# First graph layer on Trainium2: the rank-one terms and the row term as one nine-row product, with VectorE's work put in another order

## The diff under test

The rank-one term and the row term of both batches of a pair are written as one product with nine rows. The left factors (si high, a one, si low for the two batches and so on) are written into `fac_n` when the products V are copied, turned by three transposes into `fac_t`; the right factors come from `other_factor` (an identity product that brings in the bias, and one product per batch that brings in both column sums and the weighted row) and are split by ScalarE and VectorE. `relation_mix`, `input_sums`, `mixes` and `sums` go away, and the residual is added by VectorE in place of the row (`relation_add`). GpSimd adds the weighted inputs down to one block (pair 0) or two blocks (the other pairs) instead of four. The orders on TensorE and VectorE change: five row blocks, not two, may stand in the ring before the first is completed, the weighted inputs are asked for after four row blocks, and VectorE does the additions of several row blocks before their statistics and ahead of maxima. Two maxima move into the square stage; the weights of the last layer are loaded and made later.

```diff
-        MAXIMA_BEFORE = 4 * NB - 2
+        MAXIMA_BEFORE = 4 * NB - 4
+        PARTS = (1, 2, 2, 2)
-            def input_sums(p):
-                b = bank("mix", p)
-                pe.wait_ge(freed["a"], order[place["x", p, S - 1, 1]])
-                for s in range(S):
-                    for half in range(2):
-                        last = nc.tensor.matmul(ring[:, b, s * D:(s + 1) * D],
-                                                x_sum[:, s, half:half + 1].to_broadcast([P, P]), w0[:, 0:D],
-                                                start=(half == 0), stop=(half == 1))
+            def turn_factors(p):
+                pe.wait_ge(freed["d"], order[place["v", p, S - 1, 2]])
+                if p > 0:
+                    pe.wait_ge(fac_done, p)
+                for g in range(3):
+                    n = min(3, NB - 3 * g) * 32
+                    last = nc.tensor.transpose(att[0:n, 2, g * P:(g + 1) * P],
+                                               fac_plain[:, 3 * g * 32:3 * g * 32 + n], ident[:])
+                last.then_inc(fac_turned, 1)
             def weighted_inputs(p):
-                    for n in range(4):
+                    for n in range(PARTS[p]):
                         last = nc.tensor.matmul(att[:, 0, s:s + 1], weighted(p)[:, s, n, :], h_ext[:, 0, 0, D:D + 1],
...
-            def weighted_sums(p):
-                pe.wait_ge(u_copied, p + 1)
+            def other_factor(p):
+                pe.wait_ge(bias_made, 1)
+                if p > 0:
+                    pe.wait_ge(rhs_done, p)
+                to = att[0:PLACES, 1, 0:S * D].rearrange("p (s d) -> p s d", s=S)
+                nc.tensor.matmul(to, ident[:, 0:PLACES], bias0[:].unsqueeze(1).broadcast_to([P, S, D]),
+                                 start=True, stop=False, skip_group_check=True)
+                pe.wait_ge(lhs_made, p + 1)
                 for s in range(S):
-                    last = nc.tensor.matmul(att[:, 1, s * D:(s + 1) * D],
-                                            u_sb[:, s:s + 1].to_broadcast([P, P]), w0[:, 0:D], start=True, stop=True)
+                    last = nc.tensor.matmul(to[:, s, :], lhs[:, s, :, :].rearrange("p g c -> p (g c)"), w0[:, 0:D],
+                                            start=False, stop=True, skip_group_check=True)
-            def relation_mix(p, ib):
-                for s in range(S):
-                    last = nc.tensor.matmul(ring[:, b, s * D:(s + 1) * D], x_t0(p)[:, s, ib * P:(ib + 1) * P],
-                                            mix[:, s, :], start=False, stop=(s == S - 1))
+            def rank_one(p, ib):
+                if ib == 0:
+                    pe.wait_ge(fac_done, p + 1)
+                    pe.wait_ge(rhs_done, p + 1)
+                rows = slice(32 * (ib % 3), 32 * (ib % 3) + RANKS)
+                ready(nc.tensor.matmul(ring[:, b, 0:S * D], fac_t[rows, ib // 3, :], rhs_r[rows, :],
+                                       start=False, stop=True), "row", p, ib)
             for p in range(1, PAIRS):
                 values(p)
-                input_sums(p)
                 if p > 1:
                     turn_dst(S * p - S - 1)
-                for ib in range(0, 6, 2):
+                for ib in range(4):
                     relation_hop(p, ib)
-                    relation_hop(p, ib + 1)
-                    if ib == 2:
-                        weighted_inputs(p)
-                    relation_mix(p, ib)
-                    relation_mix(p, ib + 1)
-                    if ib == 2:
-                        weighted_sums(p)
+                weighted_inputs(p)
+                turn_factors(p)
+                other_factor(p)
+                relation_hop(p, 4)
+                for ib in range(5):
+                    rank_one(p, ib)
                 if p == PAIRS - 1:
                     turn_shift(1)
                 turn(p - 1, 0)
+                relation_hop(p, 5)
                 relation_hop(p, 6)
-                relation_mix(p, 6)
+                rank_one(p, 5)
+                rank_one(p, 6)
...
             def value_high(p, batches=range(S)):       # ScalarE
+                        nc.scalar.activation(fac_nr[:, b0:b0 + n, s:s + 7:6],
+                                             v_view(u % RING, n)[:, :, D:D + 1].broadcast_to([P, n, 2]), ACT.Copy)
                         nc.scalar.activation(v_hi[:, b0:b0 + n, s, :], v_view(u % RING, n)[:, :, 0:D], ACT.Copy,
                                              scale=w_r[:, 0:1]).then_inc(v_hi_done, 1)
+            def copy_factors(p):
+                act.wait_ge(fac_turned, p + 1)
+                nc.scalar.activation(fac_t[:, 0:2, :], att[0:PLACES, 2, 0:2 * P].rearrange("p (g c) -> p g c", g=2), ACT.Copy)
+                nc.scalar.activation(fac_t[0:64, 2, :], att[0:64, 2, 2 * P:3 * P], ACT.Copy).then_inc(fac_done, 1)
+            def rhs_high(p):
+                act.wait_ge(sum_ready, p + 1)
+                nc.scalar.activation(rhs_r, att[0:PLACES, 1, 0:S * D], ACT.Copy).then_inc(rhs_hi_done, 1)
...
+            def row_factors(p):                        # VectorE
+                dve.wait_ge(u_ready, p + 1)
+                for s in range(S):
+                    last = nc.vector.scalar_tensor_tensor(
+                        out=lhs_rows[:, s, :, :, 2], in0=lhs_rows[:, s, :, :, s], scalar=gb[:, 0:1],
+                        in1=att[:, 0, s:s + 1].unsqueeze(1).broadcast_to([P, 3, 3]), op0=ALU.mult, op1=ALU.add)
+                last.then_inc(lhs_made, 1)
+            def other_factor(p):
+                dve.wait_ge(rhs_hi_done, p + 1)
+                nc.vector.scalar_tensor_tensor(out=rhs_r, in0=rhs, scalar=flags[0:PLACES, 1:2],
+                                               in1=att[0:PLACES, 1, 0:S * D], op0=ALU.mult, op1=ALU.add).then_inc(rhs_done, 1)
+            def relation_add(p, ib):
                 nc.vector.tensor_tensor(pair_of(p)[:, ib, :, :], ring[:, u % RING, 0:S * D].rearrange("p (s d) -> p s d", s=S),
-                                        row[:], ALU.add).then_inc(freed["d"], 1)
+                                        pair_of(p)[:, ib, :, :], ALU.add).then_inc(freed["d"], 1)
...
                 else:                                  # VectorE, last pair
-                    maximum(S * (p - 2), 0, 7 if p == PAIRS - 2 else NB)
-                sums(p)
-                for ib in range(6):
-                    relation(p, ib)
+                    maximum(S, 0, 4)
+                    row_factors(p)
+                    maximum(S, 4, 5)
+                    other_factor(p)
+                    maximum(S, 5, 6)
+                for ib in range(5):
+                    relation_add(p, ib)
+                for ib in range(5):
+                    relation_stats(p, ib)
```

More of the change, by code:

```diff
@@ L104, in gnn_kernel @@
         gb = sb("gb", [P, 1])
-        g_i = sb("g_i", [P, 1])
         bias0 = sb("bias0", [P, D])
-        bias2 = sb("bias2", [P, D])
         w2 = sb("w2", [P, 3, D])
-        w3 = sb("w3", [P, 4, D])
+        w3_plain, w3_r = twice("w3", 4 * D)
+        w3 = w3_plain[:].rearrange("p (k d) -> p k d", k=4)
         s_j = sb("s_j", [P, NB, S, 1])
         x_sum = sb("x_sum", [P, S, 2])
[L112 to L115, removed]
+        row_plain, row_r = twice("row", S * D)
+        y_t = row_plain[:].rearrange("p (s d) -> p s d", s=S)
+        lhs = sb("lhs", [P, S, 3, 32])
+        fac_r = sb("fac_n", [P, NB * 32], F32R)
+        flags = sb("flags", [P, 2])
         turned, turned_r = twice("turned", 4 * P)
@@ L269, in gnn_kernel @@
             unit_v(0, (s,))
-        unit("d", "mix", 0)
         for ib in range(4):
             unit_at(ib)
-        for ib in range(0, NB, 2):
+        for ib in range(4):
             unit("d", "row", 0, ib)
[L275 to L278, removed]
-            if ib == 2:
[L280 to L285, removed]
+        unit("a", "wt")
+        unit_at(4)
+        unit_at(5)
+        unit("d", "row", 0, 4)
+        unit("d", "row", 0, 5)
+        unit("a", "wsd")
+        unit_at(6)
+        unit_at(7)
+        unit_x(1, 0)
+        unit("d", "row", 0, 6)
+        unit("d", "row", 0, 7)
         unit_x(1, 1)
@@ L832, in _ @@
                 values(0, (s,))
-            input_sums(0)
             for ib in range(4):
                 transposes_adj(ib)
[L836 to L847, removed]
-                if ib == 2:
[L849 to L855, removed]
+            relation_hop(0, 0)
+            turn_factors(0)
+            relation_hop(0, 1)
+            weighted_inputs(0)
+            relation_hop(0, 2)
+            other_factor(0)
+            relation_hop(0, 3)
+            for ib in range(4):
+                rank_one(0, ib)
+            pe.wait_ge(att_in, 48)
+            ready(nc.tensor.transpose(ring[:, bank("wt"), 0:P], w1[:, 0:D], ident[:]), "wt")
+            transposes_adj(4)
+            transposes_adj(5)
+            relation_hop(0, 4)
+            relation_hop(0, 5)
+            rank_one(0, 4)
```

(97 more changed lines are left out.)

106 lines of the change are left out of this document (71 added, 35 removed).

## The computation

```python
def _L0_gnn_ref(inputs, relation, g_w, g_b, weight, bias):
    b, n, d = inputs.shape
    w_j = g_w[:d]
    w_i = g_w[d:2 * d]
    w_r = g_w[2 * d]
    sj = inputs @ w_j
    si = inputs @ w_i
    res = si[:, :, None] + sj[:, None, :] + relation[None] * w_r + g_b
    agg = jnp.einsum('bij,bjd->bid', res, inputs)
    return agg @ weight + bias

x = _layernorm(x + _L0_gnn_ref(x, adj, ...))   # then:
x = _layernorm(x + _L1_gnn_ref(x, adj, ...))   # attention: softmax(leaky(e_src + e_dst), masked by adj > 0) @ h
x = _layernorm(x + _L2_gnn_ref(x, adj, adj, ...))  # Chebyshev, two hops, relu
x = _layernorm(x + _L3_gnn_ref(x, adj, adj, ...))  # three hops of adj
```

## The kernel as it stood

| what | before |
|---|---|
| median of 3 runs | 862.27 us (862.27 to 863.48) |
| profiled execution, its own time | 862.41 us |
| its span | 860.3 us |
| TensorE matmuls busy | 845.1 us, 98% |
| VectorE busy | 556.9 us, 65% |
| ScalarE busy | 287.4 us, 33% |
| GpSimd busy | 178.1 us, 21% |
| granted TensorE clock | 0.997 |

### Profiler output for the unedited kernel

The page is one execution under the profiler, slowest core; times in us unless marked ns, Lnnn a source line. Parts: engine busy times, 40 slices in busy tenths (PEclk is TensorE's granted clock), DMA queues, the critical chain, the costliest instruction groups (busy, mean ns, idle before and its releaser), DMA issues.

```text
span 860.3 us, 14993 instructions
## 1 busy us (share of the span) xinstructions
PE 845.1 (98%) x6131; PEld 792.9 (92%) x6131; DVE 556.9 (65%) x1374; ACT 287.4 (33%) x588; POOL 178.1 (21%) x238
## 2 busy tenths in 40 slices
PE   8999999999999999999999999999999999999996
PEld 7999999989888899999999999999988888888885
DVE  4577588998899976787678768551433244335555
ACT  5152625264262352425452544342123133210000
POOL 4144425141242530231023102210110000002222
PEclk9999999999999999999999999999999999999998
DMA  7533324055666795200210000000940000490123
GB/s 267 137 136 129 118 98 149 26 216 177 228 238 243 238 310 166 69 8 1 75 50 26 1 1 2 1 2 1 288 105 1 1 1 1 129 248 15 33 66 98
DMA packets 80595, 88.09 MB, mean 102 GB/s; under 512 B 3760, under 2 KB 68336, under 8 KB 79504
## 3 DMA queue, kind: packets, MB, share of 16 engines
q1 hardware_dynamic: 70144, 53.32, 21.0%
q0 software_dynamic: 9664, 33.69, 11.1%
q10 hardware_dynamic: 720, 0.13, 0.1%
HBM read 54.53 MB, written 32.60 MB: 101 GB/s over the span
## 4 chain that ended last, share of the span: by engine, by line
PE 75%; DVE 14%; DMA 5%; ACT 3%; issue 1%; POOL 1%; SPq 0%; POOLq 0%; DVEq 0%; ACTq 0%
PE ring L749 16%; PE att L698 11%; PE ring L773 10%; PE ring L810 9%; PE ring L647 9%; PE ring L712 5%; PE ring L718 3%; DVE r_plain L1338 3%; DVE r_plain L1335 3%; DVE unwanted_plain L1316 2%; PE ring L785 2%; PE ring L796 2%; PE ring L674 2%; PE ring L656 1%; ACT r_plain L1038 1%
## 5 line engine op out<-in xcount | busy, mean ns | idle before, releaser
L749 PE MATMUL ring<-r,at_hi 128*128 128x256 f32 x1024 | 191.8, 288 | 0.0
L749 PEld LDWEIGHTS ring<-r,at_hi 128*128 128x128 f32 x1024 | 159.0, 192 | 0.0
L749 PE MATMUL ring<-r,at_lo 128*128 128x256 f32 x512 | 144.9, 283 | 0.0
L698 PE MATMUL att<-h_ext_plain,r_plain 128*128 128x129 f32 x1024 | 122.4, 276 | 1.7 <-ACT r_plain L1038 1.3
L698 PEld LDWEIGHTS att<-h_ext_plain,r_plain 128*128 128x128 f32 x1024 | 118.3, 192 | 3.5 <-ACT r_plain L1038 3.1
L1038 ACT ACTIVATE r_plain<-r_plain,e_d 128x1024 f32<-128x1024 f32 x64 | 73.4, 1150 | 101.1 <-DVE r_plain L1338 101.1
L749 PEld LDWEIGHTS ring<-r,at_lo 128*128 128x128 f32 x512 | 97.9, 191 | 0.0
L647 PE MATMUL ring<-r,at_hi 128*128 128x256 f32 x512 | 94.4, 286 | 0.5 <-DVE xq L1297 0.3
L1616 POOL TENSOR_TENSOR neg_m<-mv,minus_t 128x8 f32<-128x8 f32 x24 | 13.0, 540 | 359.6 <-DVE mv L1365 170.4
L1316 DVE CUSTOM_DVE_ANT_0 unwanted_plain<-r_plain 128x1024 bf16<-128x1024 bf16 x64 | 84.1, 1315 | 1.4
L773 PE MATMUL ring<-at_hi,r 128*128 128x512 f32 x256 | 82.2, 395 | 0.4
(11 more groups left out here) (152 smaller groups left out, 1446.2 us busy)
## 6 DMA issues: line engine op xcount, KB each, us to landing
r_plain<-shift_row SPq DMA_DIRECT2D x8, 1024.0 KB, 5.3
plain_kept<-r POOLq DMA_DIRECT2D x16, 512.0 KB, 5.0
square_kept<-r POOLq DMA_DIRECT2D x32, 256.0 KB, 4.0
r_plain<-in_adj_dram SPq DMA_DIRECT2D x8, 512.0 KB, 8.9
transposed_kept<-at_hi POOLq DMA_DIRECT2D x8, 512.0 KB, 4.3
transposed_kept<-at_lo POOLq DMA_DIRECT2D x8, 512.0 KB, 4.9
r_plain<-dst_row SPq DMA_DIRECT2D x8, 512.0 KB, 4.1
r_plain<-in_adj_dram POOLq DMA_DIRECT2D x8, 512.0 KB, 5.0
```

The lines of the kernel that those rows point to most:

```text
L698: last = nc.tensor.matmul(att[:, k0, k * (D + 1):(k + 1) * (D + 1)], pt(g)[:, (b0 + k) * P:(b0 + k + 1) * P], h_ext[:, b % S, jb, :], star ...
L749: nc.tensor.matmul(ring[:, b, 0:S * D], a[:, jb, ib * P:(ib + 1) * P], z(hop, lo)[:, jb, :], start=(jb == 0 and n == 0), stop=False)
```

## Forecast, written ahead of the run

The prediction took TensorE to bound the kernel where the change acts. From 862.3 us it took 14 us of TensorE work and added 3 us of waits, giving 851 us; it predicted 850.5 us, range 845 to 857 us.

## Measured

The kernel now needs 0.54% more time.

The changed kernel takes 868.02 us (median of 5 runs, 866.13 to 869.06) against 863.12 us of the kernel before (5 runs): the ratio is 1.0054, with a 95% interval of 1.0038 to 1.0070. It is slower by half a per cent, where 850.5 us was forecast.

The account below looks back on a forecast made before the run.

Parts of the forecast that it names:

- TensorE has 14 us less to do: In the first layer's pairs, 25.6 us of TensorE products removed and about 11.5 us added.
- the transposes of the factors: Added TensorE work: three float32 transposes per pair, 24 passes at 0.14 us, 3.3 us.
- The nine-row products: Added TensorE work: 32 products of 256 columns, 4 to 9 us, say 6.
- What leaves TensorE there therefore leaves the time, unless a new wait takes its place: First layer: TensorE, busy 20.00 of 20 us, waits for almost nothing, so removed work shortens the time.
- the new chain: Weighted inputs, VectorE, product, ScalarE, VectorE, nine-row product; covered only by the fifth row block; 1 us over four pairs.
- At the full clock: In the first layer's stretches TensorE was taken as busy 20.00 of 20 us at full clock.
- Some lateness of VectorE will come back in the square stage, 2 us: Two maxima of 1.45 us move into the square stage; VectorE's lateness there returns as 2 us of TensorE waits.
- The strongest way to a slower kernel: VectorE, nearly full from 100 to 260 us, becomes the limit: 865 us; chance of slower by over 0.2%, 0.06.
- VectorE as the limit: Gain lost in the square stage, TensorE waits on late banks in each pair add 3 us; chance 0.06.

## Review

### Why the prediction was wrong

The prediction was 850.5 us (845 to 857), and the kernel took 868.02 us against 863.12 us before.

**The main cause.** The change took 10 to 13 us of work off TensorE, nearly as forecast, and all of it and more became waits of TensorE, nearly all for the other engines, behind which the clock then fell. TensorE's time outside matmuls rose from 15.2 to 29.2 us. Half clock took another 5.2 us of its speed, of which 2.2 us came back as time when products that nobody reads kept the clock up. The largest single part is VectorE's order in the third pair: it idles 2.4, 1.1 and 2.7 us for results of TensorE, and then does five masked maxima and their small operations (6.9 us) between the last row block and the values of the fourth pair. TensorE waits 2.0, 2.7 and 0.9 us there, and runs the next 6.8 us at half clock. With the maxima of that pair alone moved into the idle times the kernel took 863.1 us, 4.9 us less, waits and clock together. The other new waits are shorter, at most 1.5 us each, and spread over the pairs.

**"TensorE has 14 us less to do": about right.** The groups of the profile show 16 us less, the whole up to 13.3 us, and the kernels with the order or the waits changed 10 to 12 us. One term was counted wrong: the transposes of the factors are 12 passes and 2.0 us, not 24 and 3.3 us. The nine-row products took 5.0 us where 6 was said.

**"What leaves TensorE there therefore leaves the time, unless a new wait takes its place": the condition was what happened, and its price was the step that failed.** I gave 1 us to the four pairs, for the new chain. In the first 175 us, which hold them, TensorE was not busy for 4.5 us before and 15.4 us after, 11 us more; over the whole kernel it is 14.0 us more. That TensorE is busy 20.00 of 20 us says how much it has to do and not how far the others are behind it. They were close: the input sums, about 1 us of TensorE per pair, ran while ScalarE and VectorE finished the values, and without them TensorE waits 0.5 to 0.9 us at the first row block of each pair from the second on. The input sums and the products by mix of two row blocks, together 4.3/4 + 17.1 x 2/31 = 2.2 us, ran ahead of the weighted inputs; without them TensorE asks sooner, GpSimd has one addition more to do, and TensorE waits 1.0 and 0.8 us in the second and third pair. That these places have slack is shown by 50 useless passes of TensorE (5.7 us) put there in the kernel with the maxima moved: it did not become slower (862.1 against 863.1 us), and with the 1.7 us that one of the two profiles lost at half clock set aside they cost about 0.1 us up to the square. Of TensorE's saved work only that of the first pair arrived: the second pair's values began 3.4 us earlier than before and the third pair's only 3.1 us. Behind the waits and the half clock that follow, the square began 4.2 us later than before.

**"At the full clock": a term was missing.** I took the full clock of the profile before as given. The kernel after has 10 us at half clock, which took 5.2 us of TensorE's speed. Filling the three waits between the third and the fourth pair kept the clock at 1.00 there and the kernel took 865.8 us, 2.2 us less, with VectorE as late as before. The other 3.0 us did not come back as time: the square began 3.2 us sooner, and 1.0 us of that was lost in the stages behind it. The Trainium skill, "TensorE: Matmul & The Clock Gate", section "HAM oscillation — how this bites in real kernels", says that waits of TensorE bring its clock down to half, and counts the loss as half of the slow time. The trace agrees: it shows 27 matmuls in 6 us at 0.50 right behind the waits, and 61 in 7 us at 1.00.

**"Some lateness of VectorE will come back in the square stage, 2 us": about right in size, for a reason not settled.** From the start of the square to the first Chebyshev pair the kernel after takes 0.8 us longer than before and in that pair 1.5 us more; over the whole kernel TensorE waits 3.0 instead of 1.3 us for exponentials. With the maxima of the third pair moved the square stage took 1.6 us longer than before (124.6 against 123.0 us), which is just what that kernel had won until then (1.5 us). Two maxima more stand in that stage after the change; no run takes them out, so whether they are the reason stays open.

**The strongest way to a slower kernel was named, at 865 us, with a chance of 0.06.** The measured 868.0 us lies beyond even that. VectorE as the limit was the right rival in kind: its lateness in the pairs is what cost the most. It went wrong in place and reason. In the third pair VectorE wasn't short of time but of the right order, since the same work, ordered otherwise, gave back 4.9 us. With the maxima merely pushed behind the values the kernel took 871.3 us, because the small operations that TensorE waits for then stood behind nine maxima, a wait of 5.4 us.

What is left open: with the maxima alone moved the kernel takes 863.1 us, no less than before, so that 10 to 13 us of saved work still don't show. The remaining waits in the pairs come from the missing cover for the values, from the chain TensorE, VectorE, TensorE, ScalarE, VectorE, TensorE of the new right factors and from GpSimd's sum. With GpSimd's sum put back to four parts its waits went, and the kernel took 862.3 us, not clearly less than 863.1 us; no run shortened the chain.

### What to carry to other kernels

An engine that is busy all the time may be so only because its filler work covers others that finish just in time: before pricing removed work, find for each removed piece what the other engines finish while it runs, and count only what they are early by. In an engine with a fixed order, put long work that nobody waits for where that engine idles, never between a partner's last result and the next thing it needs, and read those idle times from an execution at the full clock. And price a wait of TensorE with what the clock may take behind it: here 5.6 us of waits between two pairs were followed by 6.8 us at half clock, 3.4 us of TensorE's speed on top of them. Not all of that is time in the end: of 5.2 us lost so in the whole kernel, 2.2 us came back when the clock was kept.

### What the runs showed of the hardware that was not expected

The clock of TensorE fell without a wait longer than 2.7 us: in the kernel after, TensorE was busy 4.27 of 7 us ahead of the fall. In the kernel with the maxima moved it fell behind stretches with 9.07 and 9.00 busy of 10 us; the changed kernel, which was the same until then and was busy 9.06 and 9.00 us, kept the full clock there.

A masked maximum took 1.22 us where it began ahead of GpSimd's instruction or with GpSimd idle, and 2.80 to 3.30 us where a product or an addition of GpSimd was under way. VectorE and then GpSimd in the kernel after:

```profile
97.65 1.22 DVE L1393 CUSTOM_DVE_ANT_0 unwanted_plain<-r_plain 128x1024 bf16<-128x1024 bf16 x1
98.91 2.80 DVE L1393 CUSTOM_DVE_ANT_0 unwanted_plain<-r_plain 128x1024 bf16<-128x1024 bf16 x1
101.75 2.80 DVE L1393 CUSTOM_DVE_ANT_0 unwanted_plain<-r_plain 128x1024 bf16<-128x1024 bf16 x1
104.60 3.30 DVE L1393 CUSTOM_DVE_ANT_0 unwanted_plain<-r_plain 128x1024 bf16<-128x1024 bf16 x1
```

```profile
97.67 5.81 POOL L1806 TENSOR_TENSOR r_plain<-xq,s_j 128x1024 f32<-128x1024 f32 x2 [5.88 <-DVE fac_n L1329]
103.55 5.47 POOL L1811 TENSOR_TENSOR r_plain<-r_plain 128x1024 f32<-128x1024 f32 x2
```

The two products of GpSimd in the first of these rows end at 100.63 and 103.48 us. The first maximum began 0.02 us ahead of GpSimd and took 1.22 us; the first product ended 1.76 us behind it. The second maximum ended at 101.71 us, 1.08 us behind the first product; the second product ended 1.77 us behind that maximum, and the third maximum, at 104.55 us, 1.07 us behind the second product. So the two engines took turns here, instruction by instruction. GpSimd pays as well: the same pair of products took 3.77 us in the kernel before, where it began ahead of the maxima, and 5.81 us here. Slow maxima were there before too, of 2.93 and 3.28 us in this pair, so the 1.45 us that the prediction took for a maximum was an average of two kinds. The additions that the change moved from TensorE to GpSimd (36 passes of TensorE) fall beside a third maximum: the 14 maxima from 95 to 136 us took 20.8 us before and 22.3 us after. The Trainium skill, "SBUF — State Buffer", section "Who interferes with whom", says that an instruction of VectorE with two inputs in SBUF and one of GpSimd that reads SBUF contend for a port that they share under an exclusive lock, and that the order of issue decides who is held up. The trace agrees: the maximum reads two inputs in SBUF, the slow ones began beside GpSimd, and the one that began first was not slow.
